# Attention and routed experts in one kernel: who stores the last rows, and the order of work behind the last attention tile

**Profile.** One profiled execution on the slowest core, in us unless ns is written; L12 is line 12 of the kernel. 1 busy time (PEld: TensorE's weight loads), 2 busy tenths in 40 slices (PEclk: granted clock), 3 DMA queues, 4 the chain that ended last, 5 costly groups with the idle time before them and its releaser, 6 DMA issues.

```text
span 275.9 us, 7248 instructions
## 1 busy us (share of the span) xinstructions
PE 265.0 (96%) x2310; PEld 235.9 (85%) x2310; DVE 201.8 (73%) x687; ACT 166.0 (60%) x444; POOL 136.7 (50%) x259
## 2 busy tenths in 40 slices
PE   7999999999999999999989889999999999999993
PEld 3789999999899999988988779999878799988992
DVE  7797789888888888899399776985437545543654
ACT  3426667777677777676794655894438344453550
POOL 3454145778787777544878424532222242222421
PEclk9999999999999999999999999999999999999998
DMA  6999998111013554534413231422201122110112
GB/s 193 278 301 379 372 374 294 41 40 41 39 40 140 174 190 170 184 139 160 124 73 118 74 114 48 122 69 71 60 18 47 53 63 64 59 58 24 61 60 61
DMA packets 19692, 34.42 MB, mean 125 GB/s; under 512 B 2392, under 2 KB 14486, under 8 KB 19643
## 3 DMA queue, kind: packets, MB, share of 16 engines
q1 hardware_dynamic: 15369, 21.26, 23.6%
q0 software_dynamic: 4128, 12.49, 13.9%
q10 hardware_dynamic: 146, 0.07, 0.1%
HBM read 27.45 MB, written 6.75 MB: 124 GB/s over the span
## 4 chain that ended last, share of the span: by engine, by line
PE 78%; POOL 7%; DVE 6%; DMA 4%; issue 3%; SPq 0%; ACT 0%; POOLq 0%; DVEq 0%
PE pS L1881 19%; PE pB L1951 10%; PE pB L1655 10%; PE pT L1566 6%; PE pB L1673 5%; PE pB L1956 5%; PE pA L1566 4%; PE pS L1609 4%; PE pA L1589 3%; PE pT L1589 2%; POOL zin L442 2%; PE pT L1683 2%; DMA W1s<-in_L_xattn_wq_dram 2%; DMA zin<-rows_dram,idxg 2%; POOL Lg L410 1%
## 5 line engine op out<-in xcount | busy, mean ns | idle before, releaser
L1881 PE MATMUL pS<-znf,W1c 128*128 128x128 f32 x576 | 70.9, 277 | 1.2 <-ACT ticks L795 1.0
L1881 PEld LDWEIGHTS pS<-znf,W1c 128*128 128x128 f32 x576 | 67.1, 192 | 3.8 <-issue 3.8
L459 POOL DMA_INDIRECT out_dram<-yo,idxs x17 | 17.3, 1021 | 71.2 <-DVE yo L1363 62.9
L747 ACT ACTIVATE hA<-pS,b1s 128x128 f32<-128x128 f32 x72 | 20.5, 368 | 35.0 <-PE pS L1881 31.9
L1951 PE MATMUL pB<-W2p,hT 128*128 128x512 f32 x136 | 38.9, 407 | 0.7 <-ACT hT L758 0.7
L1332 DVE TENSOR_SCALAR hA<-pS,b1s 128x128 f32<-128x128 f32 x72 | 20.2, 343 | 18.6 <-PE pS L1881 18.6
L607 ACT ACTIVATE Pb<-Pb 128x616 f32<-128x616 f32 x32 | 23.0, 719 | 15.8 <-DVE Pb L917 15.8
L758 ACT ACTIVATE hT<-hA 128x512 fp32r<-128x512 f32 x36 | 23.0, 644 | 14.7 <-DVE hA L1332 13.1
L442 POOL DMA_INDIRECT zin<-rows_dram,idxg x21 | 24.8, 1179 | 11.3 <-issue 5.3
L1951 PEld LDWEIGHTS pB<-W2p,hT 128*128 128x128 f32 x136 | 23.1, 189 | 5.3 <-issue 1.2
L909 DVE TENSOR_REDUCE mx<-pS 128x8 f32<-128x616 f32 x32 | 25.3, 790 | 1.8 <-PE pS L1613 1.8
(11 more groups left out here) (282 smaller groups left out, 543.4 us busy)
## 6 DMA issues: line engine op xcount, KB each, us to landing
W1s<-in_L_ffn_W_dram SPq DMA_DIRECT2D x8, 1024.0 KB, 10.0
W2s<-in_L_ffn_W_dram SPq DMA_DIRECT2D x8, 1024.0 KB, 11.2
rows_dram<-pay POOLq DMA_DIRECT2D x16, 260.0 KB, 2.5
xs<-in_x_dram SPq DMA_DIRECT2D x3, 512.0 KB, 6.3
W2s<-in_sel_dram SPq DMA_DIRECT2D x1, 385.0 KB
zin<-rows_dram,idxg POOLq DMA_INDIRECT x21, 3.7
out_dram<-yo,idxs POOLq DMA_INDIRECT x17
W1s<-in_L_xattn_wk_dram SPq DMA_DIRECT2D x1, 256.0 KB, 3.1
```

The lines of the kernel that those rows point to most:

```text
L1881: t = e.matmul(pS[:, 2 * (s % 2) + n, 128 * c:128 * c + 128], W1c[k][n][:, 128 * c:128 * c + 128], znf[s % 2][:, 128 * k:128 * k + 128], s ...
```

**Starting point.**

- median of 3 runs: 278.75 us
- lowest, highest: 278.27, 279.41 us
- profiled execution, its own time: 277.75 us
- span of the profiled execution: 275.9 us
- granted TensorE clock, mean: 0.995
- busy: PE / DVE / ACT / POOL: 265.0 / 201.8 / 166.0 / 136.7 us

**Reference program.**

```python
x = x + tanh(g_xattn[0]) * attention(layernorm(x), ctx, ctx, mask)   # 16 heads of 16
# experts, on xt = layernorm(x) as 2048 rows
gates = max(softmax(xt @ Wr + br))          # per row
idx = argmax(softmax(xt @ Wr + br))         # one expert per row
xn = layernorm(xt) * ln_g + ln_b
h = relu(xn @ W1[idx] + b1[idx])
y = (h @ W2[idx] + b2[idx]) * gates
x = x + tanh(g_ffn[0]) * y
```

**Modification.** Rows 12 to 15 are stored by SyncE; GpSimd only computes their gates, and its fourth gather (`gather(3)`, index 3) moves up to stand behind the third. ScalarE's mark that W1 is in place for slot 1 (`ticks`, or a copy where the expert changes) moves ahead of the copies of W2, and its second high part ahead of the last tile's rows. VectorE does the ranks of tiles 11 to 14 ahead of the last tile's residual, `relu(0)` ahead of the last tile's routing, and the list for slots 4 and on ahead of the low parts of slot 1; TensorE's order of ranks, counts, projection and `hidden(1, 1)` follows. The scatters' limit of indices is held in a register, and some semaphores are merged.

```diff
+        last_rsem = [sem(f"d_last_row{n}") for n in range(2)]
+        def stored(i):
+            if i < NT - 4:
+                return rsem[i % 3], 16 * (i // 3 + 1)
+            return last_rsem[i > NT - 4], 16 if i == NT - 4 else 48
 # SyncE, at its end
+            for i in range(NT - 4, NT):
+                e.wait_ge(*gated(i))
+                e.wait_ge(g["act_z"], i + 1)
+                e.wait_ge(g["act_px2"], i + 1)
+                e.dma_start(scratch[128 * i:128 * i + 128, :], pay[:, i % 3, :]).then_inc(last_rsem[i > NT - 4], 16)
 # GpSimd
+            last_token = e.alloc_register("last_token")
+            e.reg_mov(last_token, T - 1)
-                    bounds_check=T - 1, oob_is_err=False).then_inc(osem[s % 2], 16)
+                    bounds_check=last_token, oob_is_err=False).then_inc(osem[s % 2], 16)
             gather(2)
-            store_row(y - 2)
-            rstd2(z)
-            store_row(y - 1)
             e.wait_ge(g["pe_PV"], NT)
             gather(3)
-            store_row(y)
-            store_row(z)
+            gate(y - 2)
+            rstd2(z)
+            gate(y - 1)
+            gate(y)
+            gate(z)
 # ScalarE
             gate_exp(y)
+            with e.If(r_of[1][1] > 0):
+                e.wait_ge(g["pe_h"], 2)
+                W1_copy(1, 0, 1)
+            with e.Else():
+                e.activation(ticks[0][0:1, 0:1], cst[0:1, 0:1], ACT.Copy).then_inc(g["act_W1"], 1)
             W2_high(0, 0)
             W2_high(0, 1)
             W2_high(0, 2)
             W2_high(0, 3)
             high(0, 0)
-            with e.If(r_of[1][1] > 0):
-                e.wait_ge(g["pe_h"], 2)
-                W1_copy(1, 0, 1)
-            with e.Else():
-                e.activation(ticks[0][0:1, 0:1], cst[0:1, 0:1], ACT.Copy).then_inc(g["act_W1"], 1)
+            high(0, 1)
             x2_row(z)
             z_row(z)
             gate_exp(z)
-            high(0, 1)
 # VectorE
             together(stats2(y))
+            e.wait_ge(g["dve_slot"], 1)
+            r_of[0] = expert(0)
+            for x_ in range(E):
+                e.wait_ge(d_W[x_], 32)
+            new_expert(1)
             together(norm(z))
...
             together(router(y))
-            e.wait_ge(g["dve_slot"], 1)
-            r_of[0] = expert(0)
-            for x_ in range(E):
-                e.wait_ge(d_W[x_], 32)
-            new_expert(1)
-            resid(z)
-            together(stats2(z))
...
+            ranked_here = rank(1)
+            for _ in range(4):
+                next(ranked_here)
+            resid(z)
+            together(stats2(z), ranked_here)
             W1_copies(1)
-            together(rank(1))
+            e.wait_ge(g["dve_b1"], 1)
+            relu(0)
             logits(z)
             together(router(z))
             W2_low(0, 0)
             W2_low(0, 1)
-            e.wait_ge(g["dve_b1"], 1)
-            relu(0)
+            low(0, 0)
             W2_low(0, 2)
             W2_low(0, 3)
-            low(0, 0)
             low(0, 1)
...
             relu(1)
             W2_lows(1)
-            low(1, 0)
-            low(1, 1)
             new_expert(3)
...
             e.tensor_tensor(idxg[:, KA:NS], idt, ids[:, 0, 0:NL], ALU.add).then_inc(g["dve_idxg"], 1)
+            low(1, 0)
+            low(1, 1)
 # TensorE
             hidden(0, 0)
-            project(z)
             ranks(1)
             counts(1)
+            project(z)
             transpose_z(1)
             hidden(0, 1)
             hidden(1, 0)
             transpose_z(2)
+            hidden(1, 1)
             counts(2)
             ranks(2)
-            hidden(1, 1)
             output(0, (0, 1))
```

More of the change, by code:

```diff
@@ L195, in flamingo @@
         rsem = [sem(f"d_row{n}") for n in range(3)]
+        last_rsem = [sem(f"d_last_row{n}") for n in range(2)]
         EVENTS = [
             "pe_ctxT", "pe_wT", "pe_bq", "pe_all", "pe_vcol", "pe_xT", "pe_K", "pe_V", "pe_VB", "pe_Q", "pe_S",
-            "pe_PT", "pe_PV", "pe_OT", "pe_pr", "pe_lg", "pe_ln", "pe_rank", "pe_ids", "pe_ids2", "pe_sz", "pe_b1", "pe_zT", "pe_h",
+            "pe_PT", "pe_PV", "pe_OT", "pe_pr", "pe_lg", "pe_ln", "pe_rank", "pe_ids", "pe_sz", "pe_b1", "pe_zT", "pe_h",
             "pe_y",
@@ L206, in flamingo @@
             "dve_y", "dve_sy",
-            "pool_own", "pool_r1", "pool_sd", "pool_id", "pool_V", "pool_bo", "pool_xb", "pool_iota", "pool_up",
+            "pool_own", "pool_r1", "pool_sd", "pool_id", "pool_V", "pool_bo", "pool_xb", "pool_cst",
             "pool_Kbd", "pool_gate", "pool_r", "pool_sc", "pool_b96",
@@ L361, in _ @@
             e.wait_ge(g["dve_bias0"], 2)
-            e.wait_ge(g["pool_up"], 1)
+            e.wait_ge(g["pool_cst"], 2)
             e.wait_ge(g["pool_Kbd"], 2)
@@ L411, in gate @@
                 if i >= 3:
-                    e.wait_ge(rsem[i % 3], 16 * (i // 3))
+                    e.wait_ge(*stored(i - 3))
                 e.wait_ge(g["pool_own"], own.up())
@@ L454, in scatter_small @@
                     out_rows, bass.IndirectOffsetOnAxis(ap=idxs[:, NS + grp:NS + grp + 1], axis=0), yos[:, :], None,
-                    bounds_check=T - 1, oob_is_err=False).then_inc(ssem[grp], 16)
+                    bounds_check=last_token, oob_is_err=False).then_inc(ssem[grp], 16)
             def scatter(s):
@@ L491, in _ @@
                     e.wait_ge(d["cst"], 16)
-                    e.tensor_copy(iotab[:, :], cv("iota128")).then_inc(g["pool_iota"], 1)
+                    e.tensor_copy(iotab[:, :], cv("iota128")).then_inc(g["pool_cst"], 1)
                     e.memset(pay[:, :, 513:PW], 0.0).then_inc(g["pool_own"], 1)
@@ L495, in _ @@
                     e.wait_ge(d["up"], 16)
-                    e.tensor_copy(upperb[:, :], upper).then_inc(g["pool_up"], 1)
+                    e.tensor_copy(upperb[:, :], upper).then_inc(g["pool_cst"], 1)
                 if n == 3:
@@ L519, in _ @@
                 i = GA - 1 - n
-                e.wait_ge(rsem[i % 3], 16 * (i // 3 + 1))
+                e.wait_ge(*stored(i))
             gather(0)
@@ L1073, in rank @@
                 if grp == 0:
-                    e.wait_ge(g["pool_iota"], 1)
+                    e.wait_ge(g["pool_cst"], 1)
                 for i in range(lo, hi):
@@ L1523, in _ @@
             slot(1)
-            e.wait_ge(g["pe_ids2"], 1)
+            e.wait_ge(g["pe_ids"], 3)
             e.tensor_copy(idt2, ids2[:, 1, :]).then_inc(g["dve_own"], 1)
@@ L1855, in rest_ids @@
                                  stop=True, skip_group_check=True)
-                t.then_inc(g["pe_ids2"], 1)
+                t.then_inc(g["pe_ids"], 1)
             def transpose_z(s):
```

**Outcome.** Run time stayed within half a per cent, down by 0.47%.

| | before | after |
|---|---|---|
| median of 20 runs | 278.95 us | 278.19 us |
| ratio after to before | | 0.9953, 95% interval 0.9932 to 0.9974 |
| traced execution, its own time | 277.75 us | 278.49 us |
| its span, mean granted clock | 275.9 us, 0.995 | 276.7 us, 0.991 |
| first expert product (slot 0) begins | 135.15 us | 137.67 us |

What follows compares the result with a forecast made beforehand. The prediction took TensorE to bound the kernel from 143 us to the end: four seam gaps of 3.06 us less 0.5 us give about 2.5 us, or 276.2 us, range 275.1 to 277.9 us.

Steps and rivals of the forecast that it cites:

- the idle time at the seam: Between attention tiles and expert slots: TensorE's 3.06 us of gaps go, less 0.5 us, leaving about 2.5 us.
- TensorE's four gaps of 1.03, 0.30, 0.72 and 1.01 us: At the seam: waits tied to ScalarE's W1 mark, the fourth gather, the last store, and block 4's first all-rows gather.
- the 0.5 us charged: Deducted from the 3.06 us of TensorE's seam gaps, leaving about 2.5 us.
- The low parts behind the list: VectorE's low parts at the seam, now after the list, hold TensorE for 0.4 to 0.7 us.
- the transfers: At the seam: fourth gather no longer holds up the last two stores; last store lands near 150 us, not 153.64.
- the list of block 4: At the seam: no longer behind two low parts, the list for block 4's gathers should come some 3 us earlier.
- TensorE sets the time to the end: From 143 us on TensorE bounds the kernel; the change gives back at most the idle time it removes.
- VectorE was to reach the tables 0.5 us earlier: VectorE, full from 138 us on, was estimated to reach the tables only 0.5 us earlier.
- a gap of 1.61 us: VectorE's idle gap, in the stretch where it is otherwise full from 138 us on; rank work was to fill it.
- instead of 0.4: At the seam: the last projection was expected about 0.4 us later, a cost against VectorE's gain.
- The feared case: VectorE's passes stretch GpSimd's last gates, last store lands after 153.64 us, new gaps exceed old: about 279.5 us; slower 0.05.
- The register for the scatters' limit: Limit of the scatters' indices held in a register: claimed to be off the path.

**Why the prediction was right at the seam and wrong behind it.**

The main cause: in the changed kernel VectorE decides when the slots go on, and the change brought VectorE forward by less than it freed TensorE. Counted from the first expert product, VectorE's mark that the low parts of slot 2's W2 are in place came 1.53 us earlier, and TensorE was ready for it earlier still: the product that needs this mark had come 1.10 us behind it and now follows it by 0.21 us. In all eight traces TensorE reached the rows of slot 9 between 32.88 and 33.43 us after that mark, however its gaps lay in front of it; in the kernel before, TensorE did not yet wait there, so this distance alone proves nothing. The kernel took 0.9953 of the time before (interval 0.9932 to 0.9974), about 1.3 us less, with a median of 278.19 us; 276.2 us, and at most 277.9 us, had been forecast.

- Right in the sum, in part by luck: the idle time at the seam. TensorE's four gaps of 1.03, 0.30, 0.72 and 1.01 us went with what had caused them, and the way from the first expert product to the rows of slot 4 became 2.58 us shorter, where 2.5 us left of 3.06 had been forecast. But new waits took 0.93 us (0.30, 0.22 and 0.41 us), not the 0.5 us charged, and 0.33 us came from shorter busy time, for which the forecast had no term. The low parts behind the list were expected to hold TensorE for 0.4 to 0.7 us; two of the new waits, 0.71 us, were for VectorE's marks that W1 and W2 of slot 1 are in place instead.
- Right: the transfers. The fourth gather took 0.95 instead of 3.02 us of GpSimd, the last store was issued 12.27 us behind the first product and landed some 2 us later, where it had landed 18.49 us behind it, and the list of block 4 came 2.76 us earlier, against some 3 us forecast. (The 4.29 us that the forecast gave as the time from this list to the landing of its first gather run from the issue of the gather.)
- Wrong: "TensorE sets the time to the end". The step took the 2.5 us at the seam as the kernel's gain. In the traced execution the chain that ended last ran on VectorE from the last tile's residual (141.43 us) to slot 1's ReLU (155.03 us), where before it had run over GpSimd's stores. Behind the seam, where VectorE copies W1 for a new expert, VectorE needed 7.30 us from its mark for slot 2 to that for slot 3, and TensorE 7.00 us before from the one product to the other. A TensorE that arrives 2.58 us earlier waits there for marks that came only 1.53 us earlier: the stretch from the rows of slot 4 to those of slot 9 grew from 34.32 to 35.13 us, and 1.77 us were left. With four subtractions of VectorE (about 0.62 us each) taken out of the changed kernel, and nothing else, it took 276.56 us, 0.9911 of the time before, and its trace reached the rows of slot 9 another 1.20 us earlier, which shows that VectorE was the limit.
- Mis-sized: VectorE was to reach the tables 0.5 us earlier, by doing ranks in a gap of 1.61 us. It came 0.11 us earlier (11.55 against 11.66 us behind the first product). The last projection went behind the ranks and counts on TensorE, so VectorE's last residual came 0.88 us later instead of 0.4, and its one wait there turned into three of 0.76, 0.24 and 0.34 us. With the chain running through that residual, the delay counts; whether the change would give more with the projection left in its old place was not run.
- Sums that do not add: with only the stores and the gather moved the trace gained 1.50 us up to slot 9, with only the lists reordered 1.78 us, and with both 1.77 us. The forecast added the gaps one by one. In each half alone VectorE's wait of 1.37 us for the high part behind the last store was already gone, so the other half could not gain it again.
- The feared case did not come about. VectorE's subtractions did stretch GpSimd's gates, one to 1.29 us where the others took 0.29 to 0.33 us, but the last store was issued 4 us ahead of its use (149.94 against 154.33 us). The Trainium skill, "SBUF — State Buffer", section "SBUF: two separate sides", states that GpSimd and VectorE share one pair of ports under an exclusive lock; the trace agrees, with that gate at 1.29 us beside a subtraction and 0.29 us after the last one.
- The register for the scatters' limit does nothing that can be measured: put alone into the kernel before, with the merged semaphores, it gave 0.9992 (0.9958 to 1.0027), and taken out of the changed kernel 0.9961 against 0.9953.

Open: the 1.77 us of the traces lie inside the interval of the measured 1.3 us (0.7 to 1.9 us), and no more can be said of the rest. With the stores alone moved, the runs showed no gain (1.0004, interval 0.9977 to 1.0031) in spite of 1.50 us in the trace. Whether the change adds some tenths to the first 135 us was not settled; in the traces of before and after all of the 2.52 us by which the heads differ lie in the first 45 us, far ahead of the reordered work.

**What to carry to other kernels.**

Idle time of the busiest engine is only worth as much as the engine that feeds it behind that place can also come forward: follow the feeder's marks some slots on before adding up the gaps, and compare its time per slot with that of the busiest engine. When several gaps have one cause, count the cause once. A trace compares stretches well if they are counted from a common instruction; whole spans of two single executions can mislead, as here, where the faster kernel had the longer traced span.

**What the hardware showed that was not expected.**

The head of the kernel differs between the traced executions by more than the change is worth. In eight traces the first expert product began between 135.10 and 139.28 us. Four kernels whose lists of work are the same up to the last two attention tiles had 136.47, 137.67, 137.91 and 139.28 us. Between the first traces of before and after, the whole difference arises in the first 45 us: from the attention scores that begin at 41.99 us before and at 44.49 us after, the way to the first expert product takes 93.16 and 93.18 us. Four products of 77x77 near the start took 0.49 us in the trace of before and 0.78 us after; and in the stretch from 28 to 35 us the granted clock was 1.00 before and 0.76 after, a mix of 2.4 and 1.2 GHz (0.50, the lower level, from 30 to 32 us), after a stretch of small products that before has too. That stretch cost 1.33 us: from the scores ahead of it to the next ones it took 8.41 instead of 7.08 us. The page of the profile shows it as the 7 in the row of clocks of after:

```profile
PEclk9999799999999999999999999999999999999998
```

The Trainium skill, "TensorE: Matmul & The Clock Gate", section "Part 1: The HAM clock gate (the "warmup" mystery)", states that how many products run at the low clock at the start varies from run to run of one kernel. No run here shows this of one kernel: the four products took 0.49 us in both traces of the kernel before and 0.55 or 0.78 us in the other six, and the granted clock reads 1.00 from 0 to 8 us in all eight.

Where VectorE's copies of W1 stand under a condition that holds, it stood for 1.65 us ahead of the first copy with no wait that the profile shows. With 1.10 us of copies this is a good third of its 7.30 us from mark to mark.
